# Row maxima in every second place of their buffers, in a decoder-layer kernel

## The diff under test

The buffers of the maxima get a second, unused place beside each value. The reduction writes into the even places and the scale instruction reads them; its output, and all other instructions, stay as they were.

```diff
-        row_max = sb("row_max", [P, ROWS])
+        row_max = sb("row_max", [P, ROWS, 2])
...
-        x2_max = sb("x2_max", [P, TB])
+        x2_max = sb("x2_max", [P, TB, 2])
...
-                nc.vector.tensor_reduce(x2_max[:, :], x2[par], AX.X, ALU.max,
+                nc.vector.tensor_reduce(x2_max[:, :, 0], x2[par], AX.X, ALU.max,
                                         apply_absolute_value=True).then_inc(x2_max_ready, 1)
...
-                nc.vector.tensor_scalar(x2_scale[:, par, :], x2_max[:, :], 1.0 / QMAX, QEPS,
+                nc.vector.tensor_scalar(x2_scale[:, par, :], x2_max[:, :, 0], 1.0 / QMAX, QEPS,
                                         ALU.mult, ALU.max).then_inc(x2_scale_ready, 1)
...
-                nc.vector.tensor_reduce(row_max[:, cols], rows, AX.X, ALU.max,
+                nc.vector.tensor_reduce(row_max[:, cols, 0], rows, AX.X, ALU.max,
                                         apply_absolute_value=True).then_inc(row_max_ready, 1)
...
-                nc.vector.tensor_scalar(row_scale[:, cols], row_max[:, cols], 1.0 / QMAX, QEPS,
+                nc.vector.tensor_scalar(row_scale[:, cols], row_max[:, cols, 0], 1.0 / QMAX, QEPS,
                                         ALU.mult, ALU.max).then_inc(row_scale_ready, 1)
```

## What the kernel has to compute

```python
def _quant_dequant(v, axis):
    scale = jnp.max(jnp.abs(v), axis=axis, keepdims=True) / QMAX      # QMAX = 127
    scale = jnp.maximum(scale, EPS)                                   # EPS = 1e-8
    q = jnp.clip(jnp.round(v / scale), -QMAX, QMAX)
    return q * scale
...
xq = _ste(x, axis=-1)                  # forward value: _quant_dequant
w1q = _ste(w_gate_up, axis=-1)         # 2816 x 512
gate_up = jnp.einsum('bsh,oh->bso', xq, w1q)
gate, up = (gate_up[..., :I], gate_up[..., I:])
h = jax.nn.silu(gate) * up
hq = _ste(h, axis=-1)
w2q = _ste(w_down, axis=-1)            # 512 x 1408
return jnp.einsum('bsi,oi->bso', hq, w2q)
...
x = _layernorm(x + _L0_attn_ref(...))          # gated linear recurrence, 8 x 256 x 512
x = _layernorm(x + _L0_xattn_ref(8, 256, 512, L0_xattn_w, L0_xattn_u, x, ctx_2048))
x = _layernorm(x + _L0_ffn_ref(x, L0_ffn_w_gate_up, L0_ffn_w_down))
```

## Where the time went without the edit

| | us |
|---|---|
| median of 3 runs | 404.88 |
| lowest, highest | 404.61, 405.31 |
| the profiled execution's own time | 406.17 |
| its span | 404.3 |

### Its profile

How to read it: one execution, slowest core, us unless ns; L and a number is a source line. 1 busy time by engine, 2 the same in 40 slices (tenths; PEclk the granted TensorE clock), 3 DMA queues, 4 the chain that set the end, 5 groups by cost and what they waited for, 6 DMA issues and landing times.

```text
span 404.3 us, 7803 instructions
## 1 busy us (share of the span) xinstructions
PE 367.7 (91%) x2694; PEld 286.4 (71%) x2694; DVE 355.2 (88%) x639; ACT 316.2 (78%) x418; POOL 220.2 (54%) x281
## 2 busy tenths in 40 slices
PE   7988887779999999999999999999999999669982
PEld 7887787668975887678776977598749865336541
DVE  3989879986999999999999999898999899899895
ACT  4774588778858999599959995899779984975772
POOL 1527744655465815673477436663576356644661
PEclk9999899899999999999999999999999999959998
DMA  7964617062220022002200230004000300000002
GB/s 265 388 197 159 229 55 227 12 236 75 51 80 0 2 79 105 2 27 79 104 2 29 76 107 0 26 28 153 1 7 18 131 0 2 26 1 27 28 28 78
DMA packets 12843, 31.74 MB, mean 79 GB/s; under 512 B 2039, under 2 KB 5133, under 8 KB 12813
## 3 DMA queue, kind: packets, MB, share of 16 engines
q1 hardware_dynamic: 12812, 31.35, 22.8%
HBM read 27.14 MB, written 4.21 MB: 78 GB/s over the span
## 4 chain that ended last, share of the span: by engine, by line
PE 42%; DVE 17%; issue 11%; POOL 9%; ACT 9%; POOLq 0%; DVEq 0%; ACTq 0%
PE proj_ps L534 23%; PE slot_ps L643 10%; PE slot_ps L685 3%; POOL ring L1354 3%; POOL gate L1294 2%; DVE ring L1703 2%; DVE x_max L1674 2%; ACT gate L938 2%; ACT num L994 2%; PE turn_ps L590 2%; ACT xqT L1001 1%; DVE turn_ps L1617 1%; POOL rstd L1344 1%; DVE q_state L1593 1%; DVE hid_top L1724 1%
## 5 line engine op out<-in xcount | busy, mean ns | idle before, releaser
L643 PE MATMUL slot_ps<-w1q,xqT 128*128 128x512 bf16 (+1 forms) x384 | 82.1, 365 | 1.3 <-ACT xqT L1001 1.1
L1354 POOL TENSOR_TENSOR ring<-ring 128x512 f32<-128x512 f32 (+1 forms) x48 | 57.8, 1213 | 46.2 <-ACT ring L1010 44.9
L534 PE MATMUL proj_ps<-x_high,proj_high 128*128 128x256 f32 x384 | 65.1, 291 | 1.5 <-ACT forget L897 1.3
L643 PEld LDWEIGHTS slot_ps<-w1q,xqT 128*128 128x128 bf16 x384 | 35.6, 98 | 40.4 <-issue 4.2
L534 PE MATMUL proj_ps<-x_high,proj_low 128*128 128x256 f32 x384 | 62.3, 284 | 0.0
L534 PE MATMUL proj_ps<-x_low,proj_high 128*128 128x256 f32 x384 | 62.0, 283 | 0.0
L534 PEld LDWEIGHTS proj_ps<-x_high,proj_high 128*128 128x128 f32 x384 | 53.5, 190 | 3.1 <-ACT forget L897 1.5
L534 PEld LDWEIGHTS proj_ps<-x_high,proj_low 128*128 128x128 f32 x384 | 53.5, 191 | 0.0
L534 PEld LDWEIGHTS proj_ps<-x_low,proj_high 128*128 128x128 f32 x384 | 53.2, 190 | 0.0
L1329 POOL TENSOR_TENSOR den<-den,q_state 128x512 f32<-128x512 f32 x16 | 24.1, 1510 | 41.7 <-ACT q_state L965 41.2
L1010 ACT ACTIVATE ring<-ring,zero_bias,x_scale 128x512 f32<-128x512 f32 (+1 forms) x48 | 36.9, 773 | 12.5 <-DVE ring L1703 12.4
(11 more groups left out here) (157 smaller groups left out, 831.2 us busy)
## 6 DMA issues: line engine op xcount, KB each, us to landing
ring<-w_gate_up_dram SPq DMA_DIRECT2D x11, 512.0 KB, 3.8
forget<-xT_dram SPq DMA_DIRECT2D x8, 512.0 KB, 3.7
x_sb<-x_dram SPq DMA_DIRECT2D x8, 512.0 KB, 3.8
c_sb<-cT_dram SPq DMA_DIRECT2D x8, 512.0 KB, 4.5
out_dram<-late SPq DMA_DIRECT2D x12, 256.0 KB, 2.1
late<-w_down_dram SPq DMA_DIRECT2D x2, 704.0 KB, 5.8
scale_rows<-scratch_dram SPq DMA_DIRECT2D x2, 704.0 KB, 7.0
ring<-w_down_dram SPq DMA_DIRECT2D x2, 704.0 KB, 4.3
```

What stands on the lines that cost most here:

```text
L534: last = nc.tensor.matmul(out, a, b, start=(i == 0), stop=(i == len(terms) - 1))
L643: last = nc.tensor.matmul(slot_ps[:, s, half * 512:half * 512 + width], xqT[:, par, d, t * P:(t + 1) * P], w1q[:, d, half * I + at:half * ...
L1354: nc.gpsimd.tensor_tensor(hid, hid, gate_buf[:, at:at + width], ALU.mult).then_inc(hid_ready, 1)
```

## Timing with the edit

The kernel needs nearly the same time, 0.37% less.

| | before | after |
|---|---|---|
| median us | 405.35 (22 runs) | 403.53 (22 runs) |
| lowest, highest us | 404.24, 407.45 | 403.01, 406.93 |
| profiled execution's own time, span | 406.17, 404.3 | 406.35, 404.4 |

The ratio after to before is 0.9963, 95% interval 0.995 to 0.9975: faster by 0.37%, 1.5 us (the two medians lie 1.82 us apart). The 22 runs of before include the three earlier ones, whose median was 404.88.

What follows compares the result with a forecast made beforehand. The prediction took TensorE and the chain through the maximum to bound the steady rounds. It subtracted 0.54 us at 37 and 0 at 81 from 404.88, giving 404.34 us; it predicted 404.4, range 403.5 to 405.2.

Steps and rivals of the forecast that it cites:

- the steady rounds: Rounds after the first input scales, bound by TensorE and the chain through the maximum: claimed to gain nothing.
- A stepped read isn't held: VectorE's two-column scales: a read with step two escapes GpSimd's hold, taking away about 1.5 us at 37, 1.76 at 81.
- the two long scales: Row scale at 37.03 (1.66 us) and input scale at 80.96 (1.93 us), read as held behind a GpSimd instruction.
- the hold is a wait for GpSimd: VectorE's two-column scales: their excess over 153 ns was read as a hold behind a GpSimd instruction.
- The 0.54 us at 37 us: GpSimd's idle time before rms, waiting for VectorE's msq behind the row scale: 0.54 of 1.5 us won at the end.
- The forecast's way to a slower end: Earlier VectorE shifts contiguous instructions under GpSimd ones; one 1.7 us hold on the chain gives 406.1 us; slower: chance 0.10.
- a time within 0.2%: Whole kernel: time changes by no more than 0.2%, chance 0.63.
- faster by over 0.2%: Whole kernel: time falls by more than 0.2%, chance 0.27.

## Looking back

### Why the time was inside the range and the reason was wrong

**The main cause.** The change made the kernel 0.37% faster (ratio 0.9963, interval 0.995 to 0.9975) because it lengthened a buffer, and so moved x_high and x_low by 96 bytes; TensorE then takes its projection products faster. In the profiled executions the 72 products of a round's largest block take 8.17 us in place of 8.63, the round's other 72 together 0.15 us less, and five rounds 211.45 in place of 212.94 us. With the padding alone, and the maxima read packed as before, the kernel took 0.9971 of the time (0.9944 to 0.9998) and the same 211.45 us for five rounds; with the step alone and all other buffers at their old addresses 1.0007 (0.9986 to 1.0027) and 212.91 us. With x_high and x_low at their new addresses, the buffers ahead of them at their old ones and those behind 128 bytes further, the ratio was 0.9976 (0.9956 to 0.9996) and five rounds took 211.84 us, 1.10 us less of the change's 1.49; with only the buffers behind them moved to their new addresses, 0.9998 (0.9973 to 1.0022) and 212.92 us. So the place of these two makes most of the gain.

**The other 0.39 us (1.49 less 1.10).** They need not come from the other buffers. At their new addresses the 72 products of a round ran at either of two paces, 8.17 or 8.48 us, and the two appeared side by side in one execution: with these two buffers at their new addresses one block of five took 8.17 us, with the padding alone all but one did. In the first of these kernels the round with the 8.17 us block took 42.21 us, where the changed kernel took 42.24; its other steady rounds took 0.05 to 0.14 us more than those of the changed kernel. What chooses between the two paces wasn't found. The buffers between the row maxima and x_high moved only in kernels in which x_high moved too, and each kernel has one trace, so a part of theirs in that choice is neither shown nor excluded.

**What bounds the kernel: the step that failed most.** The prediction said that the steady rounds, bound by TensorE and the chain through the maximum, gain nothing. That they are bound so was right, and it is why they gained: every round the chain runs through the projection products on TensorE. The sum looked only at the two instructions that the diff names, and took the durations of all others as fixed. The two longer buffers in the same diff were not followed to what they displace.

**A stepped read isn't held: wrong.** The prediction took the two long scales as held behind a GpSimd instruction, and expected a read with a step of two to escape. The held scales took 1.62 and 1.92 us after the change, where they had taken 1.66 and 1.93. With the step and the old addresses one took 2.23 us, from just after GpSimd's multiply began until it ended. What frees the instruction is one column instead of two: then two scales took 0.21 us while the GpSimd instruction was running. The prediction had both facts in its rows (153 ns at one column, up to 1.9 us at two), but took the packed read, and not the two columns, for what lets an instruction be held. The Trainium skill has the rule in "VectorE: DVE Perf Modes", section "What auto-detection actually checks": the mode with two read ports is taken with a single source and a destination in SBUF whose outermost counts above one are both even or equal. Its page "SBUF — State Buffer", section "Who interferes with whom", says that VectorE in that mode contends with GpSimd and whoever is second waits for the whole instruction. By these rules two elements are held with a step of two as without it, and the traces agree (2.23 us with the step).

**A reading that was right: the hold is a wait for GpSimd.** The long scales end within 0.03 us of GpSimd's multiply that makes x_low: in the kernel before at 38.69 (x_low 38.67) and at 82.89 us (x_low 82.86), in the changed one at 38.36 (38.33) and 83.73 (83.71). The second one in the kernel before:

```profile
80.47 2.39 POOL L1277 TENSOR_TENSOR x_low<-forget,x_high 128x1024 fp32r<-128x1024 f32 x1
80.96 1.93 DVE L1679 TENSOR_SCALAR x_scale<-x_max 128x2 f32<-128x2 f32 x1
```

**The 0.54 us at 37 us: not won, and not confirmed.** The forecast's only gain was a wait of GpSimd for VectorE's msq, which was to vanish with the hold. GpSimd waited 0.54 us for msq after the change as before. With the holds really removed by one-column instructions the kernel took 1.0009 of the time (0.9991 to 1.0027). That form costs 0.04 us a round itself, and in its profiled execution msq waited for TensorE, and GpSimd still 0.31 us for msq. The interval leaves room for a net gain of at most 0.4 us; since the form itself costs 0.20 us over five rounds, the 0.54 us are neither shown nor excluded.

**The total.** Forecast was a gain of 0.54 us, 404.34 us; the gain was 1.5 us, by another way. The median of 403.53 us lay 0.03 us inside the range of 403.5 to 405.2, and that was luck: the two held scales gained nothing, and what gained stood in the forecast at nothing. The outcome that was called likeliest, a time within 0.2% (0.63), did not come; faster by over 0.2% had been given 0.27. The forecast's way to a slower end, that shifted contiguous instructions fall under GpSimd ones, had nothing to act on, since the scales kept their durations.

**Where part of TensorE's gain went.** In the round that begins with the reduction at 208.79 us before and at 209.32 us after the change, TensorE's MLP products (L643) end at 241.59 and 241.52 us, 32.80 and 32.20 us behind the reduction. TensorE is 0.60 us earlier (0.46 from the 72 products, the rest from the other 72), but the VectorE instruction that reads them (L1703, at 241.86 and 242.13) only 0.26 us, and the rounds became 0.27 us shorter in the mean. The chain at that place, before and after:

```profile
239.83 1.76 PE slot_ps L643 x8
...
241.81 0.05 issue
241.86 0.69 DVE ring L1703
```

```profile
239.76 1.76 PE slot_ps L643 x8
...
241.74 0.39 issue
242.13 0.69 DVE ring L1703
```

The 0.05 us ahead of VectorE's read became 0.39: TensorE's result is there, and VectorE is still at the instruction ahead in its list (L1549, at 240.99 for 1.23 us). Those 0.34 us of the 0.60 were lost to a VectorE that now comes last.

**What stays open.** Why TensorE's pace depends on these addresses. Six starts of x_high gave 8.17 to 8.64 us for the 72 products. The place within 64 bytes doesn't order them: three starts that are 32 past a multiple of 64 gave 8.63, 8.52 and mostly 8.44 us. Nor does that within 128 bytes alone: 96 past gave 8.63 and 8.52. And the address isn't the whole of it: one and the same start gave 8.48 and 8.17 us in rounds of one execution. The mechanism wasn't found.

### What to carry to other kernels

A diff that changes the size of a buffer also changes the address of every buffer behind it; before a small gain is put down to what the diff is for, run the padding without the change and the change without the padding. When a trace shows that the touched instructions kept their durations and the time still moved, compare the same loop round by round, and read a pace in every round before it is called that of a kernel: here one and the same block took 8.48 us in four rounds and 8.17 in the fifth. Here also the rounds of kernels with x_high at the old address agreed to 0.01 us as long as no instruction was added (42.38 to 42.39 us), where a median of twelve runs was uncertain by half a microsecond or more. What freed the tiny VectorE instruction from the GpSimd one here was its number of elements and not its step; before doing so, see that the wait is on the chain.

### What the runs showed of the hardware that was not expected

TensorE's pace at a granted clock of 1.00 depended on the SBUF place of the moving operand. Its products of 128x256 fp32r followed each other every 120 ns with x_high at address 135904, in every steady round of the four kernels that had it there, and every 113 or 118 ns at 136000 (sets of four 0.480, 0.453 and 0.471 us apart), with proj_high and proj_low, the other operands, at fixed addresses.

At 136000 two paces occurred at the same addresses, in two rounds of one execution. With x_high and x_low there, the buffers ahead of them at their old addresses and those behind 128 bytes further, three sets took 1.41 us in one round and 1.36 in the next:

```profile
218.51 0.64 PE L536 MATMUL proj_ps<-x_high,proj_low 128*128 128x256 f32 x4
...
219.92 0.63 PE L536 MATMUL proj_ps<-x_high,proj_low 128*128 128x256 f32 x4
```

```profile
260.76 0.62 PE L536 MATMUL proj_ps<-x_high,proj_low 128*128 128x256 f32 x4
...
262.12 0.62 PE L536 MATMUL proj_ps<-x_high,proj_low 128*128 128x256 f32 x4
```

The products of the output projection changed their pace too, though their moving operand, wo_high or wo_low, stayed in place. What moved was their other operand, xg_high or xg_low, with all buffers near it. A set of four took 0.94 us in the kernel before (from 246.98 to 247.92 us) and 0.92 us with only the buffers behind x_low moved by 96 bytes (from 247.17 to 248.09 us); there the rounds stayed as long as before, as these products aren't on the chain.

The Trainium skill, "SBUF — State Buffer", section "SBUF: two separate sides", says that on the engines' side only the pair of ports shared by VectorE and GpSimd causes contention and that TensorE never waits on anyone. The traces agree so far as they show no idle time of TensorE within these blocks, at either pace; why the pace changes with the addresses, and between two rounds at the same ones, is open.
